# Expert outputs with tokens on the partitions, b2 by a product with the routing weights, and another order of transfers and calls

**Profiler page.** How to read it: one execution, slowest core, us unless ns; L and a number is a source line. 1 busy time by engine, 2 the same in 40 slices (tenths; PEclk the granted TensorE clock), 3 DMA queues, 4 the chain that set the end, 5 groups by cost and what they waited for, 6 DMA issues and landing times.

```text
span 65.6 us, 2687 instructions; the slowest of 8 cores (63.6 to 65.6 us)
## 1 busy us (share of the span) xinstructions
PE 54.7 (83%) x1116; PEld 35.7 (54%) x1116; DVE 40.1 (61%) x169; ACT 43.5 (66%) x101; POOL 23.1 (35%) x33
## 2 busy tenths in 40 slices
PE   4747359799599997959899999999999999999800
PEld 2112337466233686848786767667666647756400
DVE  2641780077699978996764257961937606548570
ACT  0704032907999899898089998696399992996300
POOL 5603365006628999999392000008200000000000
PEclk9999999999999999999999999999999999999999
DMA  0698999400000000000000000000010000001001
GB/s 0 183 189 203 236 336 297 187 10 0 0 0 0 10 0 0 15 0 0 15 0 0 10 0 0 10 0 0 10 40 0 0 0 10 0 0 40 5 0 40
DMA packets 1739, 3.03 MB, mean 46 GB/s; under 512 B 320, under 2 KB 1344, under 8 KB 1600
## 3 DMA queue, kind: packets, MB, share of 16 engines
q1 hardware_dynamic: 1440, 2.54, 14.4%
q10 hardware_dynamic: 288, 0.33, 1.5%
HBM read 2.67 MB, written 0.20 MB: 44 GB/s over the span
## 4 chain that ended last, share of the span: by engine, by line
PE 65%; ACT 11%; DVE 8%; DMA 7%; issue 4%; SPq 1%; DVEq 0%; ACTq 0%
PE ps L850 18%; PE ps L834 17%; DMA x_all<-in_x 7%; PE ps L729 7%; PE ps L861 5%; PE ps L790 5%; PE ps L775 4%; ACT keys L307 3%; ACT gate_t L320 3%; PE ps L765 2%; PE ps L800 2%; PE ps L809 2%; ACT prob L326 2%; PE ps L743 1%; DVE x_all L570 1%
## 5 line engine op out<-in xcount | busy, mean ns | idle before, releaser
L341 ACT ACTIVATE hid<-ps,const 128x256 f32<-128x256 f32 x48 | 19.2, 484 | 5.8 <-PE ps L834 5.8
L850 PE MATMUL ps<-hid,w_sb 128*64 128x256 f32 x96 | 12.9, 389 | 0.0
L834 PE MATMUL ps<-z,w_sb 64*64 64x256 f32 x192 | 12.0, 380 | 0.2 <-issue 0.2
L570 DVE SCALAR_TENSOR_TENSOR x_all<-ps,wexp,x_all 128x64 f32<-128x64 f32 x24 | 5.7, 278 | 8.0 <-PE ps L861 8.0
L256 POOL TENSOR_TENSOR score<-score,row_max 128x512 f32<-128x512 f32 x6 | 6.3, 1042 | 6.4 <-DVE row_max L478 6.4
L834 PEld LDWEIGHTS ps<-z,w_sb 64*64 64x64 f32 x192 | 6.6, 133 | 2.5 <-DVE second_sum L580 0.6
L850 PEld LDWEIGHTS ps<-hid,w_sb 128*64 128x64 f32 x96 | 5.9, 136 | 3.4 <-issue 0.9
L474 DVE TENSOR_TENSOR score<-ps,mask_bias 128x512 f32<-128x512 f32 x6 | 4.1, 690 | 4.6 <-PE ps L765 4.6
L347 ACT ACTIVATE y_sb<-ps,const 128x256 f32<-128x256 f32 x12 | 5.9, 488 | 1.1 <-PE ps L850 1.1
L261 POOL TENSOR_TENSOR prob<-prob,row_inv 128x512 f32<-128x512 f32 x6 | 6.2, 1042 | 0.3 <-DVE row_inv L486 0.3
L307 ACT ACTIVATE keys<-ps 128x512 f32<-128x512 f32 x6 | 3.4, 595 | 4.2 <-PE ps L729 4.2
(11 more groups left out here) (69 smaller groups left out, 81.9 us busy)
## 6 DMA issues: line engine op xcount, KB each, us to landing
w_sb<-in_w SPq DMA_DIRECT2D x1, 1024.0 KB, 9.2
w_sb<-in_w SPq DMA_DIRECT2D x1, 512.0 KB, 9.9
wqk_in<-in_wqk ACTq DMA_DIRECT2D x2, 160.0 KB, 3.5
wgvo_in<-in_wgvo SPq DMA_DIRECT2D x1, 320.0 KB, 6.5
mask_bias<-in_mask SPq DMA_DIRECT2D x1, 192.0 KB, 4.7
out<-x_all SPq DMA_DIRECT2D x3, 64.0 KB, 1.6
x_all<-in_x SPq DMA_DIRECT2D x1, 128.0 KB, 4.6
x_all<-in_x SPq DMA_DIRECT2D x1, 64.0 KB, 3.2
```

Source lines behind the costliest of these rows:

```text
L341: last = a_.activation(hid[:, m, e, :], pair_of(HIDDEN, u)[:, e, GT * f:GT * f + GT], ACT.Gelu, bias=col(K_B1 + 2 * (m % BP) + e))
L570: last = v_.scalar_tensor_tensor(x_all[:, k, :], y[:, k % GP, 0, :], wexp[:, k, 2 * pair:2 * pair + 1], x_all[:, k, :], ALU.mult, ALU.add)
L834: last = t_.matmul(dst[half(b), e, GT * f:GT * f + GT], w1_sb[half(e), c:c + C], z2[half(e), g, :], start=True, stop=True)
L850: last = t_.matmul(ps[half(e), Y_BANKS[u], 0:GT], w2_sb[:, 2 * (m % BP) + e, :], hid[:, m, e, :], start=(f == 0), stop=(f == 1))
```

**Old kernel.**

| what | value |
|---|---|
| median of 3 runs | 67.54 us (67.51 to 67.83) |
| the profiled execution: its time, its span | 67.51 us, 65.6 us |
| spans of the 8 cores | 63.6 to 65.6 us |
| granted clock of TensorE, by core | 0.967 to 1.0 |
| busy: TensorE, ScalarE, VectorE, GpSimd | 54.7, 43.5, 40.1, 23.1 us |

**Task.**

```python
# _L0_conv_ref: attention over the 64 rows of each of the 96 columns, 8 heads of 32, C = 64
x = layernorm(m) * gamma + beta
a = softmax(q @ k / sqrt(32) + bias)          # q, k, v from x
x = m + (sigmoid(x @ Wg + bg) * (a @ v)) @ Wo + bo
# _L0_ffn_ref: 8 experts, the two best of each token, 64 -> 256 -> 64
gate_logits = xf @ Wg + bg
top_w, top_i = jax.lax.top_k(gate_logits, TOP_K)
top_w = jax.nn.softmax(top_w, axis=-1)
w_dense = jnp.sum(jax.nn.one_hot(top_i, E, dtype=xf.dtype) * top_w[..., None], axis=1)
for e in range(E):
    h = jax.nn.gelu(xf @ W1[e] + b1[e], approximate=False)
    out = out + w_dense[:, e:e + 1] * (h @ W2[e] + b2[e])
x = t + out                                   # xf = layernorm(t)
```

**Patch.**

`combine` now takes the hidden rows as stationary operand, 64 tokens at a time, and w2 as moving operand, so that its result in PSUM has tokens on the partitions; `accumulate` reads that PSUM bank itself. `y_evac` and `y_transpose` are gone. b2 no longer passes through a copy: the routing weights of a group are transposed (`weights_transpose`, `wT_evac`), multiplied with the eight rows of b2 (`out_bias`), and added (`add_out_bias`). The x of the later groups comes over ScalarE's queue ahead of wqk, mask and wgvo are issued once it has landed, and w1 and w2 once wgvo has landed. The small variance steps move from VectorE to GpSimd, one of the six copies of keys moves from ScalarE to VectorE, and the call order of all engines differs.

```diff
-            sp.dma_start(x_all[:, GP:TILES, :], x[:, GP:TILES, :]).then_inc(x_rest_loaded, 16)
+            sp.wait_ge(x_rest_loaded, 16)
             sp.dma_start(mask_bias[:, :, :], mask).then_inc(mask_loaded, 16)
             sp.dma_start(wgvo_in[:, :], wgvo).then_inc(wgvo_loaded, 16)
+            sp.wait_ge(wgvo_loaded, 16)
             sp.dma_start(w1_sb[:, :], w1).then_inc(w1_loaded, 16)
             sp.dma_start(w2_sb[:, :, :], w2).then_inc(w2_loaded, 16)
+            sp.wait_ge(b2_zeroed, 1)
+            b2 = consts[:, K_B2:K_B2 + EP].rearrange("(q d) r -> r q d", q=2)
+            for r in range(EP):
+                sp.dma_start(b2_rows[2 * r:2 * r + 2, :], b2[r], allow_slow_non_contiguous=True).then_inc(b2_loaded, 16)
...
         def _(act):
             a_ = nc.scalar
+            act.dma_start(x_all[:, GP:TILES, :], x[:, GP:TILES, :]).then_inc(x_rest_loaded, 16)
...
-            def y_evac(u):
-                act.wait_ge(combine_done, 2 * u + 2)
-                a_.activation(y_sb[:, u, :], ps[:, Y_BANKS[u], 0:GT], ACT.Identity, bias=col(K_B2 + u % EP)).then_inc(y_read, 1)
+            def wT_evac(g):
+                act.wait_ge(wT_done, g + 1)
+                src = pair_of(W_T, g)[half(0), :, 0:P].rearrange("p i (k s) -> p k i s", k=GP)
+                dst = wexpT[:, g, :].rearrange("p (k i s) -> p k i s", k=GP, i=2)
+                a_.activation(dst, src, ACT.Copy).then_inc(wT_read, 1)
...
             key_evac(0, 0)
-            key_evac(0, 1)
             z_evac(1)
...
             def accumulate(u):
...
-                dve.wait_ge(yT_done, u + 1)
-                y = pair_of(Y_T, u)[:, :, 0:P].rearrange("p e (k d) -> p k e d", k=GP)
+                dve.wait_ge(combine_done, u + 1)
+                y = ps[:, Y_BANKS[u], 0:GT].rearrange("p (k e d) -> p k e d", k=GP, e=2)
...
+                if pair >= 2:
+                    dve.wait_ge(out_bias_added, g + 1)
...
+            def add_out_bias(g):
+                dve.wait_ge(out_bias_done, g + 1)
+                dve.wait_ge(first_added, EP * g + 2)
+                v_.tensor_tensor(x_all[:, group(g), :], x_all[:, group(g), :], pair_of(OUT_BIAS, g)[:, :, 0:C], ALU.add).then_inc(out_bias_added, 1)
...
             first_normalised(0)
-            first_variance(1)
             first_mean_variance(2)
-            first_variance(2)
+            bias_of_mask()
             first_normalised(1)
-            bias_of_mask()
+            small_weights()
             first_normalised(2)
-            small_weights()
+            key_evac(0, 1)
             add_bias(0)
...
-            def combine(m):
-                u, f = divmod(m, 2)
-                pe.wait_ge(gelu_done, m + 1)
...
-                for e in range(2):
-                    last = t_.matmul(ps[half(e), Y_BANKS[u], 0:GT], w2_sb[:, 2 * (m % BP) + e, :], hid[:, m, e, :],
-                                     start=(f == 0), stop=(f == 1))
+            def combine(u):
+                pe.wait_ge(gelu_done, 2 * u + 2)
+                if u == 0:
+                    pe.wait_ge(w2_loaded, 16)
+                earlier = [n for n in range(u) if Y_BANKS[n] == Y_BANKS[u]]
+                if earlier:
+                    pe.wait_ge(second_added, earlier[-1] + 1)
+                elif Y_BANKS[u] == AO_BANK:
+                    pe.wait_ge(res_done, TILES)
+                for k in range(GP):
+                    for e in range(2):
+                        c = P * k + C * e
+                        for f in range(2):
+                            for i in range(2):
+                                tok = slice(P * k + S * i, P * k + S * i + S)
+                                last = t_.matmul(ps[half(i), Y_BANKS[u], c:c + C], hid[:, 2 * u + f, e, tok],
+                                                 w2_sb[:, 2 * (2 * (u % EP) + f) + e, :], start=(f == 0), stop=(f == 1))
                 last.then_inc(combine_done, 1)
 
-            def y_transpose(u):
-                dst = take_turn(Y_T, u)
-                pe.wait_ge(y_read, u + 1)
+            def weights_transpose(g):
+                dst = take_turn(W_T, g)
+                pe.wait_ge(wexp_ready, g + 1)
+                for k in range(GP):
+                    for i in range(2):
+                        last = t_.matmul(dst[half(0), i, S * k:S * k + S], wexp[half(i), GP * g + k, :], ident[half(i), half(i)],
+                                         start=True, stop=True)
+                last.then_inc(wT_done, 1)
+
+            def out_bias(g):
+                dst = take_turn(OUT_BIAS, g)
+                pe.wait_ge(wT_read, g + 1)
...
                 for k in range(GP):
                     for i in range(2):
                         tok = slice(P * k + S * i, P * k + S * i + S)
-                        for e in range(2):
-                            last = t_.matmul(dst[half(i), e, C * k:C * k + C], y_sb[half(e), u, tok], ident[half(e), half(e)],
-                                             start=True, stop=True)
-                last.then_inc(yT_done, 1)
+                        last = t_.matmul(dst[half(i), k, 0:C], wexpT[:, g, tok], b2_rows[:, :], start=True, stop=True)
+                last.then_inc(out_bias_done, 1)
...
             x_transpose(1)
-            x_transpose(2)
+            fill_values(0)
             scores(0)
...
             hidden(10)
             hidden(11)
-            y_transpose(7)
-            combine(17)
...
-            y_transpose(11)
+            weights_transpose(2)
+            combine(8)
+            combine(9)
+            out_bias(2)
+            combine(10)
+            combine(11)
```

More of the change, by code:

```diff
@@ L55 @@
 NCONST = K_FWG + E
-X_T, KEY, VAL, GATE, SCORE, PROB_T, X2_T, LOGIT, HIDDEN, Y_T = (
-    "x_t", "key", "val", "gate", "score", "prob_t", "x2_t", "logit", "hidden", "y_t")
+X_T, KEY, VAL, GATE, SCORE, PROB_T, X2_T, LOGIT, HIDDEN, W_T, OUT_BIAS = (
+    "x_t", "key", "val", "gate", "score", "prob_t", "x2_t", "logit", "hidden", "w_t", "out_bias")
 TURNS = (
[L64 to L71, removed]
+    (X_T, 0, 0), (KEY, 0, 1), (X_T, 1, 2), (VAL, 0, 0), (SCORE, 0, 1), (KEY, 1, 2), (SCORE, 1, 1), (X_T, 2, 0),
+    (SCORE, 2, 2), (KEY, 2, 1), (GATE, 0, 0), (SCORE, 3, 2), (SCORE, 4, 1), (PROB_T, 0, 0), (SCORE, 5, 2),
+    (GATE, 1, 1), (GATE, 2, 0), (PROB_T, 1, 1), (VAL, 1, 0), (VAL, 2, 1), (PROB_T, 2, 2), (PROB_T, 3, 0),
+    (X2_T, 0, 2), (LOGIT, 0, 1), (PROB_T, 4, 0), (HIDDEN, 0, 2), (HIDDEN, 1, 1), (PROB_T, 5, 0), (X2_T, 1, 2),
+    (HIDDEN, 2, 1), (LOGIT, 1, 0), (W_T, 0, 2), (HIDDEN, 3, 0), (OUT_BIAS, 0, 1), (HIDDEN, 4, 2), (HIDDEN, 5, 1),
+    (HIDDEN, 6, 0), (W_T, 1, 2), (X2_T, 2, 1), (HIDDEN, 7, 0), (OUT_BIAS, 1, 2), (HIDDEN, 8, 1), (HIDDEN, 9, 2),
+    (LOGIT, 2, 0), (HIDDEN, 10, 0), (HIDDEN, 11, 1), (W_T, 2, 2), (OUT_BIAS, 2, 0),
 )
@@ L91, in build @@
         neg_half = sb("neg_half", [P, GP])
+        b2_rows = sb("b2_rows", [C, C])
         wqk_in = sb("wqk_in", [P, 2, C + HB * C])
@@ L129, in build @@
         lead_t = sb("lead_t", [P, TILES, E])
-        wexp = sb("wexp", [P, TILES, E])
+        wexp = sb("wexp", [P, TILES, C])
+        wexpT = sb("wexpT", [C, NG, GT])
         second_sum = sb("second_sum", [P, TILES, C])
@@ L142, in build @@
         mask_loaded, w1_loaded, w2_loaded, stored = (sem(n) for n in ("mask_loaded", "w1_loaded", "w2_loaded", "stored"))
-        ident_zeroed, ident_ready, half_ready, pads_zeroed, warm_zeroed, rest_zeroed = (
-            sem(n) for n in ("ident_zeroed", "ident_ready", "half_ready", "pads_zeroed", "warm_zeroed", "rest_zeroed"))
+        ident_zeroed, ident_ready, pads_zeroed, warm_zeroed, half_ready, rest_zeroed, b2_zeroed, b2_loaded, veps_ready, veps2_ready = (
+            sem(n) for n in ("ident_zeroed", "ident_ready", "pads_zeroed", "warm_zeroed", "half_ready", "rest_zeroed", "b2_zeroed", "b2_loaded", "veps_ready", "veps2_ready"))
         a_done, wkey_ready = (sem(n) for n in ("a_done", "wkey_ready"))
         small_ready, bias_ready = sem("small_ready"), sem("bias_ready")
[L147 to L150, removed]
+        stats_done, mv_done, rstd_ready, xhat_ready, bo_added = (
+            sem(n) for n in ("stats_done", "mv_done", "rstd_ready", "xhat_ready", "bo_added"))
+        stats2_done, mv2_done, rstd2_ready, xhat2_ready = (
+            sem(n) for n in ("stats2_done", "mv2_done", "rstd2_ready", "xhat2_ready"))
         xT_done, z_ready = sem("xT_done"), sem("z_ready")
         key_done, val_done, gate_filled = sem("key_done"), sem("val_done"), sem("gate_filled")
-        key_read = [sem(f"key{i}_read") for i in range(2)]
+        key_read = [[sem(f"key{g}{i}_read") for i in range(2)] for g in range(NG)]
         val_read = [sem(f"val{q}_read") for q in range(2)]
@@ L163, in build @@
         choice_step, lead_ready, tanh_done, wexp_ready = (sem(n) for n in ("choice_step", "lead_ready", "tanh_done", "wexp_ready"))
-        hid_done, gelu_done, combine_done, y_read, yT_done, first_added, second_added, group_done = (
```

(228 more changed lines are left out.)

18 lines of the change are left out of this document (6 added, 12 removed).

**Predicted.** The prediction took the expert part to be bound by TensorE's instruction stream. 67.5 us less 2.4 for the expert part less 1.2 for the front gave 63.9 us, range 62.0 to 66.0 us.

**Effect.** Change in run time: -4.1%.

The kernel after the change took 64.83 us (median, 64.47 to 66.02), the kernel before 67.51 us beside it; the ratio is 0.9585, 95% interval 0.955 to 0.962, by which it is 2.8 us faster. The forecast was 63.9 us, 3.6 us less. A ratio is taken over those executions in which no die ran clearly longer at a lower granted clock, so it can differ a little from the quotient of the medians.

What follows compares the result with a forecast made beforehand.

Steps and rivals of the forecast that it cites:

- the front: Before the expert part: x about 1 us sooner, key copies about 0.5 us less, some given back; 1.2 us gained.
- Transposes removed: TensorE, expert part: removing the transposes of L861 takes away 5% of the chain, about 3.3 us of 65.6.
- The new combine: TensorE, expert part: same columns streamed with four times the weight loads, 0 to 1 us lost over twelve units, likeliest 0.3.
- The new products for b2: TensorE, expert part: transposing the weights and the product with b2 add about 0.6 us by the transposes' own rate.
- The expert part as a whole: TensorE's stream from about 30 us on: about 2.4 us gained after the added costs.
- What was feared here: Ahead of the first scores: wgvo lands after 12 us and holds them back by 2 us, in the strongest slower case.
- Reordered attention: Changed call order of the attention: counted as about 0 us.
- The loss of decoupling: Expert part: combine waits until accumulate frees one of two banks, about 1.1 us a unit against 1.0 us on TensorE.
- ScalarE's copies called off the path: ScalarE, expert part: it loses 5.9 us of copies, which are off the path and only give slack to the gelus.

**Why the forecast held in direction and size, and where its terms were off.**

**Main cause.** The kernel became 2.8 us faster (64.83 against 67.51 us, ratio 0.9585, interval 0.955 to 0.962) because TensorE's stream in the expert part became shorter. From the first hidden product to the last sum a core whose clock held took 31.7 us before and takes 29.3 us after, and TensorE is busy over nearly all of it in both. Putting as many transposing products back, without any use, made the kernel 4.3 us slower (69.19 against 64.94 us). About half of the gain is the new expert part itself: put into the kernel before with three calls moved, it took 66.47 us, ratio 0.976, and 30.7 us in that stretch. The rest came with the call order and the front. Putting twelve ScalarE passes back lengthened the stretch by 0.8 us (30.15 against 29.3 us) and the times by 0.7 to 1.4 us (65.63 and 66.38 against 64.94 us), so ScalarE's relief has a share too, whose size is not settled.

**Transposes removed, about 3.3 us.** Right: on core 1 they held 5.4% of a span of 65.6 us, 3.5 us, and as many products put back lengthened the stretch by 3.5 us.

**The new combine, 0 to 1 us lost over twelve units to four times the weight loads, likeliest 0.3.** The size was off on the good side. In the chain it takes 11.9 us before and after: 18.1% of 65.6 us and 19.1% of 62.4 us. Its 384 weight loads run over the products. The bound of 1 us did not follow from the forecast's own rows, though: at their upper end, 0.62 us for 16 instructions, 1.24 us a unit would have lost 2.9 us over twelve units. That the lower end held (0.47 us for 16, measured 0.5 us) was a guess that came out well.

**The new products for b2, about 0.6 us.** Mis-sized: they hold 0.84 us (weights transposed) and 0.71 us (product with b2) of the chain, 1.55 us. At the transposes' own rate, 3.3 us for 192 instructions, the 48 instructions of the six groups would be 0.8 us and not 0.6 us, so 0.2 us was a slip in the sum. The groups, each between products of another shape, took 0.16 to 0.38 us each, where 8 transposing instructions in steady flow took half of 0.23 us.

**The tail** was not in the sum. From the last product to the last sum it was 2.05 us and is 1.28 us, since VectorE now reads the unit's bank at once and one unit of sums is left instead of two.

**The expert part as a whole, 2.4 us.** The number came out as forecast (31.7 to 29.3 us), but by luck: on one side stand the tail's 0.8 us, the combine's 0.3 us and 0.2 us more for the transposes, on the other the 0.95 us by which the new products were too cheap and some small pieces of attention products in that stretch. And with the old order of the attention, three calls moved, the same expert part took 30.7 us there and gained only 1.0 us; the other 1.4 us came with the finer call order, for which the forecast had counted nothing.

**The front, 1.2 us (1 us for x over another queue, 0.5 us for one key copy less in the row, some of it given back).** This is the step that missed most. The second x transfer does land earlier, after 2.7 us instead of 4.6 us. But wqk was put behind it and now arrives last: TensorE works on the key weights until 7.04 us and begins the transposes of x only then, 0.5 us earlier than before (7.57 us) and not the forecast 1 us. The halved key copy ends near 10.9 us while TensorE still makes the values, which were moved ahead of the first scores. In the median of the cores the first scores start 0.65 us earlier (11.50 against 12.15 us), and the first hidden product only 0.3 us earlier (31.1 against 31.4 us), with the logits of group 0, 8 instructions of about 0.2 us, now in front of it. What was feared here did not come: wgvo had landed by 8.5 us (w1, which waits for it, was issued then), not after 12 us, and VectorE's key copy waited for TensorE alone. Giving the transfers back alone made 65.49 us, 0.9628 of before (0.955 to 0.9705), which times alone cannot tell from the kernel after.

**Reordered attention, about 0.** Not so, as far as the call order can be told apart at all. Ahead of the first hidden product it gave back some of what the front had gained; behind it, the order of attention and expert calls together, with the small steps moved between engines, is worth 1.4 us (30.7 against 29.3 us, with the same expert products). Which of its moves do either was not tried.

**The loss of decoupling, named as a danger.** The forecast feared that combine waits for the sums to free one of its two banks, at 1.1 us a unit against 1.0 us on TensorE. In the order that the change has, two banks were enough: the only gap in front of a combine in the chain is 0.12 us. A danger of this kind was real, but it lay elsewhere. With the expert part alone in the places of the old calls the kernel was slower than before (69.67 against 67.8 us, ratio 1.02): TensorE stood 1.95 us for a copy of the transposed weights that ScalarE had in its queue behind two gelus, and only 0.2 us for a bank, and five cores then ran at half clock, which cost about 1.5 us. With three calls moved it took 66.47 us, ratio 0.976. So the call order is not a side matter of the change: with a bad one it loses, with three calls mended it gains about 1.6 us, and in the order of the change 2.8 us or more.

**ScalarE's copies called off the path.** Not quite: with twelve passes put back the chain ran over ScalarE for the last group, and the stretch took 0.8 us longer. It bore out only that ScalarE's 5.9 us are not the gain.

**What to carry to other kernels.**

A result that must be turned can often be made turned by exchanging the stationary and the moving operand. Price the exchange by a product of the same shape that the kernel already has; here 64 columns a load cost no more than 256, 11.9 us in the chain for either. What falls away with the copy in between is also a buffer: the reader now holds the bank, so look for every place where a call waits for a reader that stands behind something else in its engine's queue, and move those calls before judging the idea. A transfer moved ahead of another on a queue shifts the wait to the other.

**What the runs showed of the hardware.**

Small products, 64 columns on a 64-column weight load, ran nearly as fast as wide ones: 64 instructions of 128x64 in 2.02 us, 16 instructions of 128x256 in 1.90 us. One of the 64 lasts 223 ns and its weight load 138 ns, but one ends every 32 ns: most of both overlaps.

With the expert part alone in the old order, a stand of TensorE of 1.95 us was followed by a granted clock of 0.50 to 0.52 for about 3.5 us on core 3 and four others; on core 1, which stood as long, the clock stayed at 1.00. What decides which core loses it, the rows do not show. The Trainium skill, page "TensorE: Matmul & The Clock Gate", Part 1, says that the clock is gated to one of two levels by how busy TensorE has been recently; the trace agrees with the two levels, 0.50 against 1.00, and on five of the eight cores with the fall behind a stand. The price here was 0.85 us on one hidden call (1.94 against 1.09 us) and about 1.5 us in all (33.5 against 32.0 us from the first hidden product to the last sum), on top of the wait itself: a wait on the busiest engine can be paid twice.
